# One layer of cross-attention and expert feed-forward on one core: head and transition in another order, wider tail stores, one load of small inputs

## The chip, the cores and the metric

The kernel runs on one core of a Trainium2 chip. The metric is the device time of one execution in microseconds. The core's engines are TensorE (PE: matmuls and transposes; weight loads are PEld), VectorE (DVE), ScalarE (ACT), GpSimd (POOL) and SyncE (SP). DMAs are issued by SP, ACT and POOL, each on a queue of its own (q1, q10, q0), and run on the core's 16 DMA engines.

## What is computed

Sixteen batches of 100 queries attend to 1444 keys each; then every one of the 1600 tokens goes through two of eight experts. Cut to what matters:

```python
def xattn(input, memory, mask, w_input, dot_scale):
    att = einsum('bqd,od->bqo', input, w_input) \
        + einsum('bqd,bkd->bqk', input * dot_scale, memory) - 1e30 * mask[:, None, :]
    return einsum('bqk,bkd->bqd', softmax(att), memory)

def moe(x):                      # 8 experts, F = 512, top 2 by softmax(x @ W_router.T)
    ...                          # the two gates are scaled to sum to 1
    y_e = (silu(x @ wg_e.T) * (x @ wu_e.T)) @ wd_e.T
    return sum over the two chosen experts of gate_e * y_e

x = x + tanh(g_xattn) * xattn(layernorm(x), ctx, mask, w_input, dot_scale)   # x [16, 100, 128]
x = x + tanh(g_ffn) * moe(layernorm(x))                                      # ctx [16, 1444, 128]
```

## The kernel before

**Attention.** One step per batch b. TensorE computes the scores of b (`score`), transposes the probabilities of b-1 (`transpose_probs`), transposes the keys of b+1 (`transpose_ctx`), and multiplies the transposed probabilities of b-1 with its keys in three groups (`attend`). In between come the transposed normalised rows of b-2 (`transpose_xn2`), its router logits (`route`) and, every second step, running counts of tokens per expert (`ranks`). ScalarE moves PSUM results to SBUF (`evict_ctxT`, `copy_qT`, `copy_probsT`, `copy_xn2T`), takes exponentials and rounds expert weights; VectorE adds the mask and takes the maximum (`masked_max`), finds the top two experts, and places tokens (`choose`, `place`, `gate_pair`); GpSimd normalises rows (`normalise1`, `normalise2`) and scatters each token's row, twice, into the DRAM table `slots` by expert (`scatter`). SyncE loads keys, masks and weights.

**The head.** The masks of the first two batches are put into PSUM by matmuls (`add_mask`): the 16 mask rows are scaled by -1e30, split into a high and a low part, and a row is picked by a matmul with `select`, three pieces of columns twice. The same scaled rows go to DRAM, from where later batches' masks are loaded as broadcasts (`load_mask`). Five small inputs are loaded one by one by ScalarE.

**The transition and the tiles.** 32 tiles of 128 gathered rows follow, each of one expert (`tile_step` on each engine): transpose the rows (`transpose_rows`), `gate_up` (six matmuls into two banks), `transpose_hidden`, `down`. Tile 0 starts while the attention ends. Tiles 0 to 7 (EARLY) hold rows of the first ten batches; tile 8 and later need tables that VectorE makes when all tokens are counted (`tile_runs`, `tile_tables`), all scatters landed, and the end of each expert's region overwritten with empty rows (`clear_tail`: 128 rows of `slots` from `tail_row` on, six by SyncE, two by ScalarE). Each tile's output is scattered to the DRAM table `results` (`scatter_result`).

**The end.** When all results are stored, SyncE and ScalarE load both results of every token in four cuts each, VectorE adds them in eight additions (`add_results`), and SyncE stores four cuts of the output.

The order on each engine is the order in which the code issues its instructions; semaphores tie the engines together. Batches count from 0, so the last step is b = 15.

## Time and profile before

| | |
|---|---|
| median of 3 timed runs | 278.25 us (278.02 to 280.96) |
| profiled execution | 282.35 us, its span 280.3 us |
| mean granted TensorE clock in the span | 0.942 of 2.4 GHz |
| busy: PE, PEld | 243.7 us (87%), 198.7 us (71%) |
| busy: DVE, ACT, POOL | 144.6 us (52%), 136.7 us (49%), 112.2 us (40%) |
| chain of work that ended last | PE 72%, DMA 8%, issue 5%, DVE 5%, ACT 4%, POOL 3% |

Busy shares are means over stages with different limits, so a stage is read by itself: what its engines do in it, which wait ends last there, and what clock TensorE was granted.

### The profile page before, as it was taken

Reading aid. Unit: us, or ns where it says so; the run is one execution under the profiler, and the core shown is the slowest. Engines: PE = TensorE matmul, PEld = TensorE weight load, DVE = VectorE, ACT = ScalarE, POOL = GpSimd, SP = SyncE. Lnnn points to the kernel's source line nnn. Section 1 sums busy time; section 2 is a strip of 40 time slices with the busy share of each in tenths; the row PEclk is TensorE's granted clock in tenths of the full one; section 3 lists DMA queues with packets and bytes.
Section 4 is the critical chain, followed back from the end, with each engine's and each line's share of the span. In section 5 each row is a group of like instructions: output and inputs, shape, how many; then the busy total and the mean of one; then the engine's idle time right before and its main releaser. Section 6 shows DMA issues by size and latency. Waiting matters only on the chain.

```text
span 280.3 us, 5798 instructions
## 1 busy us (share of the span) xinstructions
PE 243.7 (87%) x1614; PEld 198.7 (71%) x1615; DVE 144.6 (52%) x467; ACT 136.7 (49%) x302; POOL 112.2 (40%) x197
## 2 busy tenths in 40 slices
PE   6799999999999999999979499699999999998100
PEld 5646778877778877777858388588888888887100
DVE  3424666776777777878756338323343343432024
ACT  3405467655557765556736225335554554545000
POOL 3070232365644666436464635334423323324200
PEclk9669999999999999999999979979999999999855
DMA  6873777878878787877822003131111211000164
GB/s 130 223 201 98 187 184 195 208 183 245 222 214 209 210 230 217 214 190 200 309 64 53 22 2 89 55 78 58 49 48 40 58 38 38 25 22 21 41 218 120
DMA packets 17645, 36.49 MB, mean 130 GB/s; under 512 B 3692, under 2 KB 9460, under 8 KB 17620
## 3 DMA queue, kind: packets, MB, share of 16 engines
q1 hardware_dynamic: 13580, 31.36, 42.3%
q0 software_dynamic: 2560, 3.77, 4.4%
q10 hardware_dynamic: 1480, 1.05, 1.2%
q8 instruction: 13, 0.21, 0.3%
q14 instruction: 12, 0.10, 0.1%
HBM read 30.89 MB, written 5.27 MB: 129 GB/s over the span
## 4 chain that ended last, share of the span: by engine, by line
PE 72%; DMA 8%; issue 5%; DVE 5%; ACT 4%; POOL 3%; SPq 1%; POOLq 0%; ACTq 0%; DVEq 0%
PE psum L1046 14%; PE psum L1067 13%; PE psum L1170 9%; PE psum L1022 9%; PE psum L1148 6%; PE psum L1150 5%; PE psum L1149 5%; PE psum L1159 5%; DMA ctx_sb<-in_ctx 3%; DMA ctx_sb<-results 2%; PE psum L1057 2%; ACT probsT L616 2%; DMA results<-y_sb,dest 2%; POOL slots L527 1%; ACT qT L611 1%
## 5 line engine op out<-in xcount | busy, mean ns | idle before, releaser
L583 POOL DMA_INDIRECT results<-y_sb,dest x32 | 30.7, 958 | 57.4 <-DVE dest L948 24.2
L1067 PE MATMUL psum<-ctx_sb,probsT 120*100 120x128 f32 (+1 forms) x384 | 47.8, 275 | 0.0
L959 DVE SCALAR_TENSOR_TENSOR scores<-probs,row_in,psum 128x512 f32<-128x512 f32 x32 | 23.9, 747 | 41.4 <-ACT probs L691 41.3
L1067 PEld LDWEIGHTS psum<-ctx_sb,probsT 120*100 120x100 f32 (+1 forms) x384 | 43.5, 167 | 0.4 <-issue 0.2
L1046 PE MATMUL psum<-ctxT,qT 128*100 128x512 f32 (+1 forms) x96 | 43.5, 591 | 0.0
L527 POOL DMA_INDIRECT slots<-pair_rows,slot_i x32 | 33.5, 1046 | 21.3 <-issue 7.9
L691 ACT ACTIVATE probs<-psum 128x512 f32<-128x512 f32 x32 | 19.1, 597 | 38.1 <-PE psum L1150 38.1
L1170 PE MATMUL psum<-w_down,hidT 128*128 x256 | 35.5, 284 | 0.8 <-ACT y_sb L706 0.6
L782 DVE CUSTOM_DVE_ANT_0 scores<-psum,maskb 100x1444 f32<-100x1444 f32 x16 | 26.6, 1661 | 14.5 <-PE psum L1046 14.5
L1170 PEld LDWEIGHTS psum<-w_down,hidT 128*128 128x128 f32 x256 | 32.7, 200 | 1.2 <-issue 1.2
L1148 PE MATMUL psum<-w_hi,rowT_hi 128*128 x64 | 28.5, 445 | 2.5 <-issue 1.0
L611 ACT ACTIVATE qT<-psum 128x100 f32<-128x100 f32 x16 | 4.1, 254 | 51.4 <-PE psum L1057 44.5
L1046 PEld LDWEIGHTS psum<-ctxT,qT 128*100 128x100 f32 x96 | 15.6, 173 | 18.9 <-issue 18.9
L1022 PE MATMUL psum<-identity,ctx_sb 120*128 120x120 f32 (+1 forms) x192 | 24.1, 277 | 4.0 <-DMA ctx_sb<-in_ctx 1.6
L1150 PE MATMUL psum<-w_hi,rowT_lo 128*128 x64 | 25.7, 401 | 0.0
L1022 PEld LDWEIGHTS psum<-identity,ctx_sb 120*128 120x128 f32 (+1 forms) x192 | 20.8, 146 | 6.9 <-issue 5.1
L1149 PE MATMUL psum<-w_lo,rowT_hi 128*128 x64 | 25.6, 400 | 0.0
L450 POOL TENSOR_SCALAR var<-mv 100x1 f32<-100x1 f32 x16 | 3.7, 228 | 53.4 <-DVE mv L767 53.2
L652 ACT ACTIVATE probs<-scores,negmax 100x1444 f32<-100x1444 f32 x16 | 24.0, 1501 | 0.0
L606 ACT ACTIVATE ctxT<-psum,wi_col,ds_col 128x484 f32<-128x484 f32 (+1 forms) x32 | 22.4, 748 | 2.6 <-PE psum L1022 2.6
L616 ACT ACTIVATE probsT<-psum 120x400 f32<-120x400 f32 (+1 forms) x48 | 20.7, 512 | 3.2 <-PE psum L1057 3.2
L1057 PEld LDWEIGHTS psum<-identity,probs 100*120 100x120 f32 (+1 forms) x192 | 18.7, 156 | 3.3 <-issue 3.3
(138 smaller groups left out, 372.4 us busy)
## 6 DMA issues: line engine op xcount, KB each, us to landing
ctx_sb<-in_ctx SPq DMA_DIRECT2D x16, 720.0 KB
maskb<-mask_scaled SPq DMA_DIRECT2D x14, 564.1 KB
w_raw<-in_w_experts SPq DMA_DIRECT2D x16, 256.0 KB, 5.8
row_in<-slots SPq DMA_DIRECT2D x32, 65.0 KB, 1.9
w_down<-in_w_experts SPq DMA_DIRECT2D x4, 512.0 KB, 7.3
ctx_sb<-results SPq DMA_DIRECT2D x4, 200.0 KB
ctx_sb<-results ACTq DMA_DIRECT2D x4, 200.0 KB
out<-x_all SPq DMA_DIRECT2D x4, 200.0 KB
```

The source lines that it names most:

```text
L527: nc.gpsimd.indirect_dma_start(slots, bass.IndirectOffsetOnAxis(ap=slot_i[:, b, j:j + 1], axis=0), pair_rows[:, b, j, :], None).then_inc(s ...
L583: nc.gpsimd.indirect_dma_start(results, bass.IndirectOffsetOnAxis(ap=dest[:, s:s + 1], axis=0), y_sb[:, s, :], None).then_inc(y_stored[s], 16)
L616: nc.scalar.activation(probsT[0:n, g * GROUP:(g + 1) * GROUP, :], ring_ps[g][0:n, 0:GROUP * Q].rearrange("p (c q) -> p c q", c=GROUP), ACT ...
L782: nc.vector.tensor_tensor_reduce(out=scores[0:Q, :], in0=scores_ps[0:Q, 0:K], in1=maskb[:, b % 2 if b >= MASKED else 1, :], scale=1.0, sca ...
L1022: last = nc.tensor.transpose(ring_ps[g][:, at:at + rows[c]], ctx_sb[0:rows[c], s, c, :], identity[0:rows[c], 0:rows[c]])
L1046: last = nc.tensor.matmul(scores_ps[0:Q, n:n + m], qT[:, b % 2, :], ctxT[:, n:n + m], start=(b >= MASKED), stop=True)
L1057: last = nc.tensor.transpose(ring_ps[g][0:rows[c], at:at + Q], probs[0:Q, starts[c]:starts[c] + rows[c]], identity[0:Q, 0:Q])
L1067: last = nc.tensor.matmul(attn_ps[0:Q, 0:D], probsT[0:rows[c], c, :], ctx_sb[0:rows[c], b % RING, c, :], start=(c == 0), stop=(c == CHUNKS ...
L1148: nc.tensor.matmul(ps, rowT_hi[:, o, :], hi, start=True, stop=False)
L1149: nc.tensor.matmul(ps, rowT_hi[:, o, :], lo, start=False, stop=False)
L1150: last = nc.tensor.matmul(ps, rowT_lo[:, o, :], hi, start=False, stop=True)
L1170: last = nc.tensor.matmul(y_ps, hidT[:, o, c * P:(c + 1) * P], w_down[:, bass.ds(e * F + c * P, P)], start=(c == 0), stop=(c == FC - 1))
```

## The change

- **Head.** The five small inputs come in one array `w_small` (128 x 12), by one DMA. The mask is padded to 3 x 512 columns and loaded a second time as pieces of 512: 32 rows, and its first six rows again on partitions 32 to 37; ScalarE scales all 38 rows into `first_split`, VectorE overwrites the last six with the low part, and one matmul with `select` picks a high and a low row together. Batch 0's three mask matmuls come before its query's transpose. The rows for DRAM are loaded after batch 1's x, scaled and stored after batch 0's eviction; SyncE's wait for that store now stands ahead of the mask of batch 2, the fourth context load and the last x.
- **Attention.** A query is transposed after the first group of `attend`, and copied after the eviction of the keys.
- **Transition.** TensorE's order around the last step and tiles 0 to 3 changes; batch 13's routing moves behind the last scores, and its choice and the placing of batches 12 and 13 behind the last `masked_max`. GpSimd scatters batch 10 in step 15 and each later batch one place later. All eight tail stores are SyncE's; they start when batches 12 and 13 are placed and write 384 rows, three on each partition. GpSimd waits for them ahead of batch 14's scatter; SyncE no longer does ahead of tile 8's load. The tables are made in four parts (tiles 3 to 6 instead of 3 and 4), and tile 8's rows are transposed after tile 6's hidden rows.
- **Widths.** Masks are loaded to 112 partitions; the later x loads, the result loads and the output stores take 96 rows, and 4 rows apart; the four rows of the results are loaded by GpSimd. The last four result stores do not wait for the ones before.

TensorE at the start of the program, before, then changed (L1000 and L1037 are warm-up matmuls; `xn` is the normalised query, `ctx_sb` the keys, `w_hi` and `w_lo` the mask's parts, `ctxT,qT` the scores):

```order
L1000 MATMUL psum<-identity 128x128 x10
L1004 MATMUL psum<-identity,xn 128x100
L1000 MATMUL psum<-identity 128x128 x3
L1022 MATMUL psum<-identity,ctx_sb 128x121 x4
L1022 MATMUL psum<-identity,ctx_sb 128x120 x8
L1032 MATMUL psum<-w_hi,select 100x512
L1033 MATMUL psum<-w_lo,select 100x512
L1032 MATMUL psum<-w_hi,select 100x512
L1033 MATMUL psum<-w_lo,select 100x512
L1032 MATMUL psum<-w_hi,select 100x420
L1033 MATMUL psum<-w_lo,select 100x420
L1046 MATMUL psum<-ctxT,qT 100x512 x2
```

```order
L1037 MATMUL psum<-identity 128x128 x10
L1069 MATMUL psum<-w_hi,select 100x512 x2
L1069 MATMUL psum<-w_hi,select 100x420
L1042 MATMUL psum<-identity,xn 128x100
L1037 MATMUL psum<-identity 128x128 x2
L1059 MATMUL psum<-identity,ctx_sb 128x121 x4
L1059 MATMUL psum<-identity,ctx_sb 128x120 x8
L1082 MATMUL psum<-ctxT,qT 100x512 x2
```

The mask matmuls are three instead of six and moved ahead of the query's transpose and of the keys.

TensorE after the last scores and the probabilities of batch 14, before, then changed (`pair_rows` are normalised rows, `xn2T` their transpose for the router, `row_in` the rows of a tile, `probs` the probabilities of batch 15, `chosen` the counts):

```order
L1067 MATMUL psum<-ctx_sb,probsT 100x128 [waits probsT_done,x2_done]
L1067 MATMUL psum<-ctx_sb,probsT 100x128 x3
L1075 MATMUL psum<-identity,pair_rows 128x100 [waits xn2_done,logits_done]
L1067 MATMUL psum<-ctx_sb,probsT 100x128 [waits probsT_done,x2_done]
L1067 MATMUL psum<-ctx_sb,probsT 100x128 x3
L1081 MATMUL psum<-wr_sb,xn2T 100x8 [waits xn2T_done]
L1067 MATMUL psum<-ctx_sb,probsT 100x128 [waits probsT_done,x2_done]
L1067 MATMUL psum<-ctx_sb,probsT 100x128 x3
L1138 MATMUL psum<-identity,row_in 128x128 [waits row_loaded0,scores_done]
L1057 MATMUL psum<-identity,probs 121x100 [waits probs_done]
```

```order
L1101 MATMUL psum<-ctx_sb,probsT 100x128 [waits probsT_done,x2_done]
L1101 MATMUL psum<-ctx_sb,probsT 100x128 x3
L1101 MATMUL psum<-ctx_sb,probsT 100x128 [waits probsT_done,x2_done]
L1101 MATMUL psum<-ctx_sb,probsT 100x128 x3
L1101 MATMUL psum<-ctx_sb,probsT 100x128 [waits probsT_done]
L1101 MATMUL psum<-ctx_sb,probsT 100x128 x3
L1164 MATMUL psum<-identity,row_in 128x128 [waits row_loaded0,scores_done]
L1109 MATMUL psum<-identity,pair_rows 128x100 [waits xn2_done,logits_done]
L1091 MATMUL psum<-identity,probs 121x100 [waits probs_done]
```

The wait for batch 13's normalised rows moved from the middle of batch 14's attention to behind it and behind the first tile's rows.

GpSimd ahead of the results, before, then changed (the last gates, then the scatters of batches 14 and 15):

```order
L513 TENSOR_SCALAR gate<-gate,tanh_g 100x2 [waits gate_step]
L514 COPY pair_rows<-gate 100x2 [waits gate_step]
L515 TENSOR_TENSOR pair_rows<-gate,ratio 100x2
L527 DMA slots<-pair_rows,slot_i 13952x130 [waits placed,scattered1,last_gates_done]
L527 DMA slots<-pair_rows,slot_i 13952x130
L527 DMA slots<-pair_rows,slot_i 13952x130 [waits placed,scattered1]
```

```order
L532 TENSOR_SCALAR gate<-gate,tanh_g 100x2 [waits gate_step]
L533 COPY pair_rows<-gate 100x2 [waits gate_step]
L534 TENSOR_TENSOR pair_rows<-gate,ratio 100x2
L546 DMA slots<-pair_rows,slot_i 14464x130 [waits scattered1,placed,tails_stored,last_gates_done]
L546 DMA slots<-pair_rows,slot_i 14464x130
L546 DMA slots<-pair_rows,slot_i 14464x130 [waits placed,scattered1]
```

The wait for the tail stores is new here; it left the load of tile 8's rows on SyncE.

The diff, cut to its core:

```diff
-REGION = 1728
+REGION = 1792
...
-SP_TAILS = 6
+TAIL_ROWS = 384
...
             def load_x(g):
                 b0, b1 = X_GROUPS[g]
-                sp.dma_start(x_all[:, b0:b1, :], x[:, b0:b1, :]).then_inc(x_loaded[g], 16)
+                if g < 2:
+                    sp.dma_start(x_all[:, b0:b1, :], x[:, b0:b1, :]).then_inc(x_loaded[g], 16)
+                else:
+                    sp.dma_start(x_all[0:MAIN, b0:b1, :], x[0:MAIN, b0:b1, :]).then_inc(x_loaded[g], 16)
+                    sp.dma_start(x_all[MAIN:Q, b0:b1, :], x[MAIN:Q, b0:b1, :]).then_inc(x_loaded[g], 16)
...
             load_x(0)
-            sp.dma_start(mask_rows, mask).then_inc(mask_raw, 16)
+            sp.dma_start(first_raw[0:LOW, :], pieces[0:LOW, :]).then_inc(first_loaded_mask, 16)
+            sp.dma_start(first_raw[LOW:first_rows, :], pieces[0:MASKED * PIECES, :]).then_inc(first_loaded_mask, 16)
             load_ctx(0)
             load_x(1)
+            sp.dma_start(mask_rows, mask[:, 0:K]).then_inc(mask_raw, 16)
             load_ctx(1)
             load_x(2)
             load_ctx(2)
-            load_ctx(RING - 1)
             sp.wait_ge(mask_stored, 16)
             load_mask(MASKED)
+            load_ctx(RING - 1)
             load_x(3)
...
             def clear_tail(e):
...
-                sp.dma_start(slots[bass.ds(at, P), :], empty[:, :]).then_inc(tails_stored, 16)
+                sp.dma_start(slots[bass.ds(at, TAIL_ROWS), :].rearrange("(p r) d -> p r d", r=SPREAD),
+                             empty[:, :, :]).then_inc(tails_stored, 16)
...
             for b in range(B):
+                if b == B - 1:
+                    pair_landed(0)
+                    scatter(b - 5)
...
-                if b == B - 2:
-                    pair_landed(0)
-                if B - 2 <= b:
-                    scatter(b - 4)
...
-            pair_landed(1)
-            scatter(12)
+            scatter(11)
             root2(B - 2)
             normalise2(B - 2)
             pair_landed(1)
-            scatter(13)
+            scatter(12)
             root2(B - 1)
             normalise2(B - 1)
+            pair_landed(1)
+            scatter(13)
             last_gates()
+            pool.wait_ge(tails_stored, 16 * E)
             pair_landed(1)
             scatter(14)
...
-                if k % 2 == 0:
+                if k % 2 == 0 and k < LOOP_END:
                     wait(pool, y_stored[(k - 1) % YRING], i * 16 + 16 * ((k + YRING - 1) // YRING) if k else 0)
...
+            nc.gpsimd.dma_start(first_sb[MAIN:Q, :, :], last_pairs(0)).then_inc(rest_loaded[0], 16)
+            nc.gpsimd.dma_start(second_sb[MAIN:Q, :, :], last_pairs(1)).then_inc(rest_loaded[1], 16)
...
-                nc.vector.tensor_tensor_reduce(out=scores[0:Q, :], in0=scores_ps[0:Q, 0:K], in1=maskb[:, b % 2 if b >= MASKED else 1, :],
+                nc.vector.tensor_tensor_reduce(out=scores[0:Q, :], in0=scores_ps[0:Q, 0:K], in1=maskb[0:Q, b % 2 if b >= MASKED else 1, :],
...
             def step(b):
                 score(b)
                 if b >= 1:
-                    transpose_probs(b - 1, b + 1 < B)
-                else:
-                    pe.wait_ge(ctxT_act, 1)
-                    transpose_q(1)
+                    transpose_probs(b - 1)
                 if b + 1 < B:
                     transpose_ctx(b + 1)
-                if b == 0:
-                    keep_warm(4)
...
+                if 2 <= b < B - 1:
+                    transpose_xn2(b - 2)
+                if b >= 1:
                     attend(b - 1, 0, 1)
...
+                if b + 1 < B:
+                    transpose_q(b + 1)
...
             keep_warm(10)
+            add_mask(0)
             transpose_q(0)
-            keep_warm(3)
+            keep_warm(2)
             transpose_ctx(0)
...
             pe.wait_ge(scores_done, B)
             transpose_rows(0, 0, first_rowT_ps)
-            transpose_probs(B - 1, False)
-            ranks(LAST - 1)
+            transpose_xn2(B - 3)
+            transpose_probs(B - 1)
+            route(B - 3)
             pe.wait_ge(early_ready, 1)
             pe.wait_ge(w_lo_done, B)
             gate_up(0, 0)
-            attend(B - 1, 0, 2)
+            ranks(LAST - 1)
             pe.wait_ge(probsT_done, B * GROUPS)
             transpose_rows(0, 1)
-            attend(B - 1, 2, GROUPS)
+            attend(B - 1, 0, GROUPS)
```

## Rows read from the trace of the kernel before

**Rows 1.** The page, part 2: 40 slices of 7.0 us; tenths busy, GB/s.
```profile
DMA  6873777878878787877822003131111211000164
GB/s 130 223 201 98 187 184 195 208 183 245 222 214 209 210 230 217 214 190 200 309 64 53 22 2 89 55 78 58 49 48 40 58 38 38 25 22 21 41 218 120
```

**Rows 2.** Busy time of each engine by stage, then clock, DMA share, GB/s.
```profile
0.00:26.40 26.40, 21.61 (x86) 14.66 (x88) 8.29 (x18) 9.15 (x13) 8.37 (x42) 0.81 0.69 173
26.40:141.70 115.30, 113.29 (x833) 90.28 (x833) 83.87 (x289) 71.04 (x147) 54.48 (x94) 1.00 0.77 208
141.70:186.20 44.50, 35.59 (x225) 30.63 (x223) 20.89 (x83) 18.42 (x43) 22.56 (x34) 0.92 0.21 53
186.20:257.00 70.80, 70.36 (x457) 60.96 (x456) 26.25 (x71) 36.92 (x96) 23.93 (x25) 1.00 0.15 42
257.00:280.30 23.30, 2.83 (x20) 2.23 (x20) 5.26 (x8) 1.20 (x4) 2.87 (x3) 0.67 0.36 114
```

**Rows 3.** Timeline, head: start, length, engine, line; in brackets the idle before.
```profile
9.62 2.67 PE L1022 MATMUL psum<-identity,ctx_sb 121*128 121x121 f32 x12 [1.59 <-DMA ctx_sb<-in_ctx]
...
12.22 0.74 PE L1032 MATMUL psum<-w_hi,select 16*100 16x512 f32 x1
...
12.41 0.78 DVE L745 TENSOR_SCALAR ctxT<-psum,ds_col,wi_col 128x480 f32<-128x480 f32 x1 [1.74 <-PE psum L1022]
...
14.88 4.67 PE L1046 MATMUL psum<-ctxT,qT 128*100 128x512 f32 x6
...
21.48 0.78 DVE L745 TENSOR_SCALAR ctxT<-psum,ds_col,wi_col 128x480 f32<-128x480 f32 x1
...
23.73 2.67 PE L1046 MATMUL psum<-ctxT,qT 128*100 128x512 f32 x6
```

**Rows 4.** DMA issues from 0 to 20 us: KB each, us to landing.
```profile
mask_scaled<-w_down ACTq DMA_DIRECT2D x1, 90.2 KB, 8.0
...
gates_in<-in_g_ffn ACTq DMA_DIRECT2D x1, 0.5 KB, 7.8
```

**Rows 5.** DMA queues from 6.5 to 8 us: packets, MB, share of 16 engines.
```profile
q1 hardware_dynamic: 75, 0.11, 24.4%
q10 hardware_dynamic: 211, 0.01, 8.6%
```

**Rows 6.** Timeline of one attention step (b = 14), TensorE and ScalarE.
```profile
133.41 1.27 PE L1057 MATMUL psum<-identity,probs 100*121 100x100 f32 x12
...
134.03 0.25 ACT L611 ACTIVATE qT<-psum 128x100 f32<-128x100 f32 x1 [3.20 <-PE psum L1057]
134.18 1.29 ACT L616 ACTIVATE probsT<-psum 121x400 f32<-121x400 f32 x3
...
134.83 1.43 PE L1022 MATMUL psum<-identity,ctx_sb 121*128 121x121 f32 x12
```

**Rows 7.** TensorE groups, 141.7 to 186.2 us: busy, mean ns, then idle before.
```profile
L1138 PE MATMUL psum<-identity,row_in 128*128 128x128 f32 x10 | 2.9, 292 | 2.1 <-DMA row_in<-slots 2.1
...
L1075 PE MATMUL psum<-identity,pair_rows 100*128 100x100 f32 x3 | 0.8, 278 | 4.4 <-POOL pair_rows L495 4.4
```

**Rows 8.** The chain that ended last, 140 to 183 us: start, length, what.
```profile
176.49 1.73 DMA slots<-empty
...
179.00 1.83 DMA row_in<-slots
```

**Rows 9.** Timeline of SyncE's queue, 134 to 184 us.
```profile
168.04 5.83 SPq L401 DMA_DIRECT2D slots<-empty  x6
```

**Rows 10.** Timeline of GpSimd, 134 to 184 us.
```profile
168.59 1.11 POOL L527 DMA_INDIRECT slots<-pair_rows,slot_i  x1 [3.96 <-DVE slot_i L846]
...
177.30 0.99 POOL L583 DMA_INDIRECT results<-y_sb,dest  x1 [2.23 <-DMA slots<-pair_rows,slot_i]
```

**Rows 11.** Timeline, the end.
```profile
260.88 0.96 POOL L583 DMA_INDIRECT results<-y_sb,dest  x1 [2.10 <-DMA results<-y_sb,dest]
...
272.15 0.69 DVE L979 TENSOR_TENSOR x_all<-x_all,ctx_sb 100x512 f32<-100x512 f32 x1 [2.62 <-DMA ctx_sb<-results]
```

More of the change, by code:

```diff
@@ L78, in build @@
     CUTS = 4
+    MAIN = Q // 16 * 16
+    WIDE = (Q + 15) // 16 * 16
+    PIECES = 3
+    PIECE = mask.shape[1] // PIECES
+    LOW = 32
+    assert PIECE == 512 and K <= PIECES * PIECE and MASKED * PIECES <= LOW
+    SPREAD = TAIL_ROWS // P
+    assert TAIL_ROWS >= (TOKENS - PARTS[-2][1] * Q) + P - 1 and PARTS[-2][1] * Q + TAIL_ROWS <= REGION
     CUT = B // CUTS
@@ L303, in build @@
         second_loaded = [sem(f"second_loaded{m}") for m in range(CUTS)]
+        rest_loaded = [sem(f"rest_loaded{j}") for j in range(2)]
         first_added = sem("first_added")
@@ L408, in _ @@
                     sp.wait_ge(tails_ready, 1)
-                    for e in range(SP_TAILS):
+                    for e in range(E):
                         clear_tail(e)
@@ L928, in _ @@
             statistics1(3)
-            dve.wait_ge(tanh_done, 1)
             for b in range(B):
@@ L941, in tile_step @@
                 n = i * YRING + k
-                if 0 < k and k + 1 < T:
+                if 0 < k and k + 1 < T and k != EARLY - 1:
                     rowT_low(i, k + 1)
@@ L981, in _ @@
             residual(B - 2)
+            statistics2(B - 2)
+            attention_gain(B - 1)
             rowT_low(0, 0, first_rowT_ps)
-            statistics2(B - 2)
+            top_two(B - 3)
+            choose(LAST - 1)
+            place(LAST - 1)
             gate_pair(LAST - 1)
-            place(LAST - 1)
-            attention_gain(B - 1)
+            rowT_low(0, 1)
             over_tiles(dve, tile_step, between)
@@ L1029, in add_mask @@
                 wait(pe, scores_done, b)
-                for n in range(0, K, 512):
-                    m = min(512, K - n)
-                    nc.tensor.matmul(scores_ps[0:Q, n:n + m], select[:, b, :], mask_hi[:, n:n + m], start=True, stop=False)
-                    nc.tensor.matmul(scores_ps[0:Q, n:n + m], select[:, b, :], mask_lo[:, n:n + m], start=False, stop=False)
+                for t, n in enumerate(range(0, K, PIECE)):
+                    m = min(PIECE, K - n)
+                    nc.tensor.matmul(scores_ps[0:Q, n:n + m], select[:, b * PIECES + t, :], first_split[:, 0:m], start=True, stop=False)
             def score(b):
-                if b < MASKED:
+                if 0 < b < MASKED:
                     add_mask(b)
```

218 lines of the change are left out of this document (111 added, 107 removed).

## The prediction

> **What bounds the kernel now.** The stage table comes first [rows 2]. In 26.4 to 141.7 us TensorE is busy 113.29 of 115.30 us at full clock, and in 186.2 to 257 us 70.36 of 70.80 us: in these two stages only less matmul work or the last few idle tenths could help. The other three are where time can be found. The head (0 to 26.4 us) holds 21.61 us of TensorE time at a mean granted clock of 0.81. The transition (141.7 to 186.2 us: last attention step and the first eight tiles) holds 35.59 us of TensorE time in 44.50 us, at 0.92. After 257 us TensorE is done; the end waits for stores, loads and eight additions.
>
> In the head the reader should see what the first scores wait for [rows 3]: the transposes of batch 0's keys start at 9.62 us because their load lands only then; the mask matmuls follow at 12.22 us, the scores at 14.88 us. TensorE was granted 1.2 of its 2.4 GHz here: the first scores take 4.67 us, the second 2.67 us. In the transition TensorE idles 4.4 us in three waits for normalised rows from GpSimd (L1075), and 2.1 us for the ninth tile's rows [rows 7]. Those rows were asked for late because the last tail store, issued by ScalarE, landed at 176.49 + 1.73 us, and SyncE loads them from 179.00 us on [rows 8]. At the end, the last pair of result stores waits for the pair before it, and the additions for the result loads [rows 11].
>
> **What the sum is made against.** The profiled execution took 282.35 us (span 280.3, 2.05 us around it); the median of the timed runs is 278.25 us, 4.1 less. Two stretches of half clock stand in the profile's transition: 0.08 of 44.5 us [rows 2], so about 6.8 us at half clock, a loss of up to 3.4 us. I take it that most runs did without them. The forecast is for a run of the changed kernel, which I expect to lack them too, so it is compared with 282.35 with the 3.4 us in the sum, or with about 278.9 without.
>
> **Head: -6.5 us (-2.9 to -8.5).** Four terms, each to the second scores' end.
> 1. Mask matmuls. Batch 0's three now come ahead of the first transposes, not six after them. The transposes' last third is evicted by 12.41 + 0.78 = 13.19 us, so the scores could start at 13.3 instead of 14.88 [rows 3]: -1.6. What they need is ready sooner too: ScalarE scales 38 x 512 in place of 16 x 1444, and the low part is a product and a subtraction on 6 rows.
> 2. Arrival of batch 0's keys. Five small loads become one. In 6.5 to 8 us SyncE's queue moved 0.11 MB at 24% of the engines while ScalarE's queue handled 211 packets, nearly all tiny [rows 5]; one gate, half a kilobyte, took 7.8 us to land [rows 4]. I estimate that the keys land at 7.6 instead of 9.6 us, one more mask issue ahead of them included: -2.0, between 0 (the small loads were not the cause) and -2.4.
> 3. Clock. With masks, one transpose and two warm-up matmuls between 6 and 8 us TensorE has less idle time ahead of the transposes. If the full clock holds, scores take 2.67 instead of 4.67 us and the twelve transposes 1.43 [rows 6] instead of 2.67 [rows 3], together -3.2; if not, 0. Half: -1.6.
> 4. Batch 1. Three mask matmuls instead of six, and no four warm-up matmuls ahead of them: scores can start when the eviction at 21.48 + 0.78 us is done, at 22.4 instead of 23.73 [rows 3]: -1.3.
>
> What moves behind these is hidden. The masks of the other batches are scaled and stored later, and SyncE waits for that store ahead of the third batch's mask, the fourth context load and the last of x. The store took 8.0 us [rows 4]. If it starts near 11.5 us and takes as long, mask, context and x (about 1.7 MB at some 200 GB/s, [rows 1]) are in by 28 us; their readers come at 26 to 28 us after the gain. That is tight only if the store is no faster; without that cover up to 2 us come back, inside the range.
>
> **Attention: -1.6 us (+0.5 to -2.0).** ScalarE copies the next query (0.25 us) ahead of the probabilities; TensorE's context transposes start 0.15 us after its last probability transpose (133.41 + 1.27 to 134.83) [rows 6]. The query now goes through after the first group of the attention matmuls, so this gap closes. The whole stage idles only 2.0 us [rows 2], which bounds the gain; thirteen steps of 0.12 give 1.6. The copy now stands ahead of the exponentials; these have over 2 us to spare before the next probability transposes, which hides it. Masks on 112 partitions move 12% more bytes, with DMA at a share of 0.77 [rows 2]: nothing.
>
> **Transition: -9.2 us (-4 to -11).** The order now lets TensorE run batch 14's attention and the early rows while GpSimd normalises, and GpSimd normalises batches 14 and 15 each one scatter earlier. Walking the new order through the durations of before, batch 14's rows are ready before TensorE gets to them, so the 4.4 us go; that is sure. The second term is the ninth tile's rows. Tail stores start after the fourteenth batch rather than the last, so SyncE no longer waits for them, nor ScalarE issues two. Eight at 5.83 / 6 = 0.97 us [rows 9] occupy SyncE for 7.8 us from about 150 us; behind them in its queue is only the ninth tile's load, which needs the tables anyway. What is late next is the tables, whose four parts are spread over tiles 3 to 6. I leave the 2.1 us wait as it was, and 1.0 us of register loads. All matmul time at full clock is 35.59 - 3.4 = 32.2, so the stage takes 32.2 + 3.1 = 35.3 instead of 44.5 us: -9.2. The ends: only the 4.4, or nearly all of 8.9 + 3.4.
>
> **End: -2.3 us (-0.5 to -3.5).** The last four result stores no longer wait for each other: the last one's data was ready 0.5 us before it could go, -0.5. Result loads on 96 rows: in the slices of the loads and output stores DMA is busy 0.6 and 0.4 at 218 and 120 GB/s, while in attention it reaches 0.8 and once 309 GB/s [rows 1]. So 100 rows leave engines unused. 1.57 MB at 309 GB/s take 5.1 us, against 7.5 for the 1.64 MB of before at 218: -2.4 if all were transfer, 0 if the rate stays; I take -1.5. The four remaining rows come from GpSimd, about a microsecond of issue each (0.96) [rows 11] and then about 2.2 us to land: near 268.5 us, before the second operand's old 272.15, so the first addition does not wait longer. The output store, -0.3.
>
> The Trainium skill's page "DMA: Bandwidth & Descriptors" (section "Why a DMA increments its semaphore by 16 and not by 1") says that a transfer uses the largest number of engines up to 16 that divides its slowest dimension, ten for 100 rows and sixteen for 96. By that rule the loads would shrink to ten sixteenths, 7.5 to 4.7 us, and the end would give 3.6 instead of 2.3. The 0.6 in rows 1 agrees with ten of sixteen.
>
> **Sum.** 6.5 + 1.6 + 9.2 + 2.3 = 19.6; 282.35 - 19.6 = **262.7 us**. The ends: 282.35 - 25.0 = 257.3, and 282.35 - 6.9 = 275.4.
>
> **Rivals.**
> - *The start stays as it was* (chance 0.18): keys at 9.6 us and half clock through the first scores. For it: a clock once lowered came back only at the end of the first scores. Against it: rows 5. Head -2.9, so 266.3 us.
> - *GpSimd's scatters become the last* (0.10). From batch 14's scatter to the first result store pass 8.7 us [rows 10], and the ninth tile needs all scatters landed. Batch 14's now also waits for the 1.6 MB of tails. If this chain ends 5 us after the tables, the transition gives 4: 267.9 us.
> - *The split loads bring nothing* (0.05): main part and four rows share the engines, and the loads are limited elsewhere. End -0.8, so 264.2 us. The same page's "Rules for kernel authors" advise against splitting a transfer over disjoint partitions, because the parts serialise on the same engines.
> - *Slower than before* (0.04): the tail stores themselves. Three times the bytes, in eight stores of 200 KB. One store of 65 KB took 1.73 us [rows 8], which alone would be 38 GB/s; at that rate the eight end 42 us after 150 us, scatters follow 8.7 us later, and the ninth tile runs some 17 us later than before: about 289 us. It decides from about 46 GB/s downwards, where the end of the stores eats all other gains. Against it: six were issued 0.97 us apart and none piled up, so at least 67 GB/s.
>
> **How the numbers follow.** The forecast's own case holds 0.63, within 258 to 267 us. The first three rivals lie inside one range with it; 8 in 10 are held by 257.5 to 270 us; above it lie the small ends of several terms at once, below it the large ones. A change of 1% (2.8 us) is about what a measurement can tell from none. Faster by over 1%: 0.93; within 1%: 0.03, the low ends all at once; slower: 0.04, the last rival.
>
> **What the new profile would show.** Head: first key transposes near 7.6 us, first scores 2.5 to 2.7 us long, second scores ending near 20 us. Attention: no gap between probability and context transposes. Transition: no wait for normalised rows, one wait of about 2 us for the ninth tile's rows, about 35 us in all. End: DMA share near 0.9 in the result loads, and the first additions ahead of 7 us after the loads are issued. Wrong it would be if SyncE's wait for the mask store, or GpSimd's for the tails, appears in the chain of waits with several microseconds.

## The result and the profile after

The changed kernel takes 269.29 us in the median of ten runs (266.53 to 272.52), the kernel before 279.65 us in ten (278.02 to 282.58): a ratio of 0.9615, interval 0.9564 to 0.9666. That is 10.4 us less. The forecast was 262.7, so 6.6 us of the expected gain did not come. The profiled execution took 267.47 us (span 265.7). The profiled executions of the kernel before (282.35 us) and of rows100 below are slow ones of their kernels, over 1.5% above the fastest; ratios and intervals compare fast executions alone.

First the stage table of the changed kernel, cut at the same events as [rows 2] (end of the second scores; probability transposes of the last attention step; ninth tile's gate products; last hidden transposes). Columns: stretch, length, busy time of TensorE, its weight loads, VectorE, ScalarE, GpSimd, then granted clock, DMA share, GB/s.

```profile
0.00:19.44 19.44, 15.79 (x70) 10.76 (x72) 7.81 (x18) 8.15 (x13) 8.93 (x42) 1.00 0.69 165
19.44:132.15 112.71, 112.67 (x834) 90.45 (x833) 83.46 (x289) 72.58 (x147) 54.42 (x94) 1.00 0.95 234
132.15:168.03 35.88, 31.93 (x224) 27.73 (x223) 20.71 (x83) 17.72 (x43) 21.73 (x33) 0.99 0.30 87
168.03:240.03 72.00, 71.46 (x457) 61.87 (x456) 26.25 (x71) 36.97 (x96) 24.90 (x26) 0.98 0.16 45
240.03:265.70 25.67, 2.83 (x20) 2.22 (x20) 5.27 (x8) 1.19 (x4) 4.05 (x5) 0.61 0.37 104
```

Against [rows 2] the lengths change by -7.0, -2.6, -8.6, +1.2 and +2.4 us, together the 14.6 us between the two spans. Two things stand out. The end, forecast 2.3 us shorter, is 2.4 us longer. And the profiles tell of 14.6 us where the medians tell of 10.4: the clock column differs too. In the head it is 1.00 after and was 0.81 before; how much of that the change causes stays open, as the experiments show. The fourth stage is 1.2 us longer at a clock of 0.98: behind the wait for the ninth tile's rows the changed kernel's profile, too, has a stretch at 1.2 GHz, from about 167 to 171 us.

```profile
166.00:168.00 2.00, 1.48 (x10) 1.32 (x9) 0.29 (x1) 0.28 (x1) 0.96 (x1) 0.82 0.28 65
168.00:170.00 2.00, 2.00 (x7) 1.59 (x6) 0.36 (x2) 0.49 (x2) 0.96 (x1) 0.50 0.35 104
170.00:172.00 2.00, 2.00 (x15) 1.73 (x14) 0.44 (x1) 1.07 (x2) 0.00 (x0) 0.83 0.32 74
```

The head after the change, timeline (start, length, engine, line; in brackets the idle before). It answers to [rows 3].

```profile
8.71 1.45 PE L1059 MATMUL psum<-identity,ctx_sb 121*128 121x121 f32 x12 [0.63 <-DMA ctx_sb<-in_ctx]
...
10.29 0.78 DVE L757 TENSOR_SCALAR ctxT<-psum,small 128x480 f32<-128x480 f32 x1 [4.84 <-PE psum L1059]
...
11.21 2.64 PE L1082 MATMUL psum<-ctxT,qT 128*100 128x512 f32 x6 [1.04 <-DVE ctxT L757]
...
16.80 2.64 PE L1082 MATMUL psum<-ctxT,qT 128*100 128x512 f32 x6
```

Keys land at 8.71 us, scores follow the eviction at once and take 2.64 us.

One attention step (answers to [rows 6]): the context transposes begin where the probability transposes end, 123.91 + 1.25 us.

```profile
123.91 1.25 PE L1091 MATMUL psum<-identity,probs 100*121 100x100 f32 x12
125.16 1.43 PE L1059 MATMUL psum<-identity,ctx_sb 121*128 121x121 f32 x12
```

TensorE's groups from 132.15 to 168.03 us (busy, mean ns, idle before), against [rows 7]: the row transposes still wait 2.2 us, the transposes of normalised rows (L1109) no longer wait.

```profile
L1164 PE MATMUL psum<-identity,row_in 128*128 128x128 f32 x10 | 3.0, 296 | 2.2 <-DMA row_in<-slots 2.2
...
L1109 PE MATMUL psum<-identity,pair_rows 100*128 100x100 f32 x3 | 0.8, 259 | 0.0
```

The chain that ended last, from 240 us on (start, length, what). GpSimd issues the two loads of the four remaining rows; they hold 7.64 us of the chain, and the first addition waits for them.

```profile
244.71 2.23 DMA results<-y_sb,dest
...
247.65 0.63 POOL ctx_sb L616
...
248.39 7.64 DMA ctx_sb<-results
...
256.15 0.70 DVE x_all L1010
```

The main loads ran at a higher share and rate than before, as forecast: the DMA share from 250 to 254 us is 0.97 and 0.99, at 315 and 259 GB/s, where [rows 1] had 0.6 at 218.

```profile
250.00:252.00 2.00, 0.00 (x0) 0.00 (x0) 0.00 (x0) 0.00 (x0) 0.00 (x0) 0.50 0.97 315
252.00:254.00 2.00, 0.00 (x0) 0.00 (x0) 0.00 (x0) 0.00 (x0) 0.00 (x0) 0.50 0.99 259
254.00:256.00 2.00, 0.00 (x0) 0.00 (x0) 0.00 (x0) 0.00 (x0) 0.00 (x0) 0.50 0.24 66
```

So the data was nearly all there by 254.5 us, but VectorE began its first addition only at 256.15 us, as it waited for the last 64 KB.

### The profile page after: what moved, and what is told of

It is laid out like the page before. It is cut to its first block, busy times and chain, and to the rows that moved or that the text cites. A ratio compares the mean times of both kernels' runs of the same rounds, so it can differ in the third digit from the quotient of the medians.

```text
span 265.7 us, 5758 instructions
## 1 busy us (share of the span) xinstructions
PE 234.7 (88%) x1598; PEld 193.0 (73%) x1599; DVE 143.5 (54%) x467; ACT 136.6 (51%) x302; POOL 114.0 (43%) x199
## 4 chain that ended last, share of the span: by engine, by line
PE 81%; DMA 8%; DVE 4%; issue 2%; SPq 1%; ACT 1%; POOL 1%; POOLq 0%; DVEq 0%
PE psum L1101 16%; PE psum L1082 14%; PE psum L1196 10%; PE psum L1059 8%; PE psum L1174 7%; PE psum L1091 6%; PE psum L1176 6%; PE psum L1175 6%; PE psum L1185 5%; DMA ctx_sb<-in_ctx 4%; DMA ctx_sb<-results 3%; PE psum L1164 1%; DVE x_all L1013 1%; DVE x_all L1010 1%; DVE scores L985 1%
## 5 line engine op out<-in xcount | busy, mean ns | idle before, releaser
L1082 PE MATMUL psum<-ctxT,qT 128*100 128x512 f32 (+1 forms) x96 | 41.5, 568 | 1.2 <-DVE ctxT L757 1.0
L1196 PE MATMUL psum<-w_down,hidT 128*128 x256 | 34.6, 279 | 1.8 <-issue 1.2
L1196 PEld LDWEIGHTS psum<-w_down,hidT 128*128 128x128 f32 x256 | 31.3, 193 | 2.5 <-issue 2.5
L1082 PEld LDWEIGHTS psum<-ctxT,qT 128*100 128x100 f32 x96 | 15.0, 166 | 18.6 <-issue 18.6
L627 ACT ACTIVATE ctxT<-psum,small 128x484 f32<-128x484 f32 (+1 forms) x32 | 22.3, 748 | 4.1 <-PE psum L1059 4.0
L1091 PEld LDWEIGHTS psum<-identity,probs 100*120 100x120 f32 (+1 forms) x192 | 19.8, 155 | 5.3 <-issue 5.3
L1059 PE MATMUL psum<-identity,ctx_sb 120*128 120x120 f32 (+1 forms) x192 | 22.9, 269 | 0.8 <-DMA ctx_sb<-in_ctx 0.6
L1059 PEld LDWEIGHTS psum<-identity,ctx_sb 120*128 120x128 f32 (+1 forms) x192 | 19.7, 141 | 4.0 <-DMA ctx_sb<-in_ctx 2.0
L1091 PE MATMUL psum<-identity,probs 100*120 100x100 f32 (+1 forms) x192 | 20.1, 254 | 0.0
```

The source lines that it names most:

```text
L1059: last = nc.tensor.transpose(ring_ps[g][:, at:at + rows[c]], ctx_sb[0:rows[c], s, c, :], identity[0:rows[c], 0:rows[c]])
L1082: last = nc.tensor.matmul(scores_ps[0:Q, n:n + m], qT[:, b % 2, :], ctxT[:, n:n + m], start=(b >= MASKED), stop=True)
L1091: last = nc.tensor.transpose(ring_ps[g][0:rows[c], at:at + Q], probs[0:Q, starts[c]:starts[c] + rows[c]], identity[0:Q, 0:Q])
L1196: last = nc.tensor.matmul(y_ps, hidT[:, o, c * P:(c + 1) * P], w_down[:, bass.ds(e * F + c * P, P)], start=(c == 0), stop=(c == FC - 1))
```

## Experiments

Each is an edit of the changed kernel; the ratio is to the kernel before, run on the same chip (changed kernel: 0.9615). The time "to an addition" counts from the issue of the first result load.

### The end

**rest_first.**

```diff
+            sp.dma_start(first_sb[MAIN:Q, :, :], last_pairs(0)).then_inc(rest_loaded[0], 16)
             for m in range(0, CUTS, 2):
                 sp.dma_start(first_sb[0:MAIN, m * CUT:(m + 1) * CUT, :], pairs(0, m)).then_inc(first_loaded[m], 16)
+            act.dma_start(second_sb[MAIN:Q, :, :], last_pairs(1)).then_inc(rest_loaded[1], 16)
             for m in range(1, CUTS, 2):
                 act.dma_start(first_sb[0:MAIN, m * CUT:(m + 1) * CUT, :], pairs(0, m)).then_inc(first_loaded[m], 16)
...
-            nc.gpsimd.dma_start(first_sb[MAIN:Q, :, :], last_pairs(0)).then_inc(rest_loaded[0], 16)
-            nc.gpsimd.dma_start(second_sb[MAIN:Q, :, :], last_pairs(1)).then_inc(rest_loaded[1], 16)
```

> The changed kernel with the result rows of the last four queries loaded first in the queues of SyncE and ScalarE, ahead of the eight main loads, and no longer by GpSimd behind them. In the changed kernel the first addition begins 9.1 us after the first load is issued (before: 4.4), though DMA is nearly done by then. Theory A (the first addition waits for the four rows, which sit behind 1.5 MB on the same engines): the first addition begins 3.5 to 5 us after the issue, the last is bound by the last main load, and the time falls by 3 to 5 us against the changed kernel. Theory B (the main loads themselves take longer on 96 rows, the four rows only seem last): the first addition comes at 7 us or later and the time falls by less than 1.5 us.

266.93 us, ratio 0.9534 (0.9476 to 0.9592). Timeline of its end:

```profile
247.50 0.31 SPq L438 DMA_DIRECT2D ctx_sb<-results  x1
...
252.44 0.69 DVE L1007 TENSOR_TENSOR x_all<-x_all,ctx_sb 100x512 f32<-100x512 f32 x1 [12.13 <-DMA ctx_sb<-results]
254.51 0.69 DVE L1010 TENSOR_TENSOR x_all<-x_all,ctx_sb 100x512 f32<-100x512 f32 x1 [1.38 <-DMA ctx_sb<-results]
```

The first addition comes 4.9 us after the first issue instead of 9.1; from that issue to the span's end pass 15.8 us instead of 18.7. That is theory A, with 2.9 us just under its lower edge: the four rows waited in the main loads' wake. In the changed kernel their loads took 6.8 us from issue to landing in the median, much as the main loads did (6.5 and 6.7). The median time agrees (-2.4), though its interval overlaps that of the changed kernel. The edit changes the place of these loads and also who issues them; whether GpSimd could have issued them first just as well, no run shows.

**rows100.** Loads and stores on all 100 rows; the four rows' loads, their waits and ScalarE's last store fall away.

```diff
-                sp.dma_start(first_sb[0:MAIN, m * CUT:(m + 1) * CUT, :], pairs(0, m)).then_inc(first_loaded[m], 16)
+                sp.dma_start(first_sb[:, m * CUT:(m + 1) * CUT, :], pairs(0, m)).then_inc(first_loaded[m], 16)
```

> The changed kernel with result loads and output stores on 100 rows again, as before the change; everything else stays. Theory A (the split of the loads cost the end 2.4 us): 2 to 3 us faster than the changed kernel, and from the first result load to the end of the span 15.8 us as before, not 18.7. The prediction's term (the split gains 1.8 us with the output store): 1.5 to 2 us slower. If neither: within 1 us, and the longer end of the profile has another cause.

267.69 us, ratio 0.9522 (0.9469 to 0.9575): 1.6 us faster than the changed kernel, with intervals that just overlap, where the prediction's term makes it slower. To the span's end 16.6 us. Its loads run at the old share (window of the same columns as above), its additions begin 4.5 and 8.5 us after the first issue:

```profile
254.00:256.00 2.00, 0.00 (x0) 0.00 (x0) 0.10 (x1) 0.00 (x0) 0.00 (x0) 0.50 0.62 216
```
```profile
251.40 0.69 SPq L439 DMA_DIRECT2D ctx_sb<-results  x2
...
255.90 0.69 DVE L1000 TENSOR_TENSOR x_all<-x_all,ctx_sb 100x512 f32<-100x512 f32 x1 [11.68 <-DMA ctx_sb<-results]
259.85 0.69 DVE L1003 TENSOR_TENSOR x_all<-x_all,ctx_sb 100x512 f32<-100x512 f32 x1 [3.26 <-DMA ctx_sb<-results]
```

From the first issue to the span's end, then: 18.7 us with the four rows last (18.2 to 18.7 in eight profiles with this end), 15.8 with the four rows first, and without a split 16.6 here but 15.8 in the kernel before, whose span ends at 280.3 us:

```profile
264.45 0.70 SPq L420 DMA_DIRECT2D ctx_sb<-results  x2
```

The order of the split costs 2.4 to 2.9 us. A gain of the split as such is not shown: the two unsplit ends differ by as much as it could be.

**loads_mixed.** rest_first, and the two loads of a cut side by side:

```diff
             for m in range(0, CUTS, 2):
                 sp.dma_start(first_sb[0:MAIN, m * CUT:(m + 1) * CUT, :], pairs(0, m)).then_inc(first_loaded[m], 16)
-            for m in range(0, CUTS, 2):
                 sp.dma_start(second_sb[0:MAIN, m * CUT:(m + 1) * CUT, :], pairs(1, m)).then_inc(second_loaded[m], 16)
```

> The kernel with the four rows' loads first (the run rest_first), and in each queue the two loads of one cut next to each other instead of both cuts' first operands ahead of both cuts' second ones. In rest_first the first addition began 4.9 us after the first load, the second only 2.1 us later, and the other six ran back to back. Theory A (the second operand's place in the queue holds the additions back): the second addition follows within 1 us, and the last ends 1 to 2 us earlier. Theory B (all loads share the engines and land together near 7 us): no change within 0.5 us.

264.23 us, ratio 0.9475 (0.9418 to 0.9532). The second addition now follows the first by 1.0 us (252.40 and 253.40), the last ends 10.7 us after the first issue (rest_first: 11.9), the span 14.55 us after it. This profile agrees with theory A, but the ratio's interval overlaps that of rest_first, and mixed_warm (below), with the same loads, does not repeat it: its second addition follows by 2.1 us, and its span ends 15.6 us after the first issue. In best these are 1.2 and 15.15 us. So the order gains between 0.2 and 1.3 us in three profiles, and its size stays open.

```profile
253.73 0.69 DVE L1005 TENSOR_TENSOR x_all<-x_all,ctx_sb 100x512 f32<-100x512 f32 x1 [11.90 <-DMA ctx_sb<-results]
255.81 0.69 DVE L1008 TENSOR_TENSOR x_all<-x_all,ctx_sb 100x512 f32<-100x512 f32 x1 [1.39 <-DMA ctx_sb<-results]
```

### The head and its clock

**mask_back.** The three mask matmuls behind the key transposes again, and three warm-up matmuls ahead of these instead of two.

```diff
-                if 0 < b < MASKED:
+                if b < MASKED:
                     add_mask(b)
...
-            add_mask(0)
```

> The changed kernel with batch 0's three mask matmuls after the key transposes again (with three warm-up matmuls for two ahead of them), as before the change. By the prediction's first term the matmuls stand in the way of the scores: scores 0.9 to 1.6 us later than the end of the eviction allows. Theory B (the eviction of the transposes, 1.0 us in which TensorE idles, covers them): the scores start within 0.2 us of the end of the eviction and the term is nothing, apart from the clock, which may fall more often as TensorE has 1 us more idle time ahead of the keys.

267.55 us, ratio 0.9578 (0.9518 to 0.9637): not slower, and the intervals overlap. TensorE's timeline shows why:

```profile
8.69 1.45 PE L1059 MATMUL psum<-identity,ctx_sb 121*128 121x121 f32 x12 [0.96 <-DMA ctx_sb<-in_ctx]
10.07 0.89 PE L1069 MATMUL psum<-w_hi,select 38*100 38x512 f32 x3
11.19 2.64 PE L1082 MATMUL psum<-ctxT,qT 128*100 128x512 f32 x6 [0.22 <-DVE ctxT L757]
```

Three mask matmuls take 0.89 us and lie inside the wait for the eviction. Theory B: where they stand is worth nothing at full clock. Six would not have fitted, by an estimate of twice 0.89 us for a wait of 1.1.

**five_loads.** The five loads of before, with the first two (bias and scale) on a semaphore of their own.

```diff
-            act.dma_start(small[:, :], w_small).then_inc(small_loaded, 16)
+            for c0, c1 in ((0, 1), (1, 2), (2, 3), (3, 4), (4, 4 + E)):
+                act.dma_start(small[:, c0:c1], w_small[:, c0:c1], allow_slow_non_contiguous=True).then_inc(scale_loaded if c0 < 2 else small_loaded, 16)
```

> The changed kernel with the small inputs loaded by five loads again instead of one (ScalarE's queue); everything else stays. Theory A (the tiny loads held back the keys of batch 0, as the prediction has it): first key transposes 1 to 2 us later than 8.7 us, second scores end 1 to 2 us later than 19.4 us. Theory B (the keys land when their own 720 KB and what SyncE queued ahead have moved): first key transposes within 0.3 us of 8.7 us and no change in time, unless the later tanh or the scales delay something by up to 1 us.

270.54 us, ratio 0.9646 (0.9592 to 0.9701), inside the changed kernel's interval. Its keys start at 9.51 us. But eight profiles with the changed kernel's own head had them between 8.21 and 9.63, so one profile can't tell 0.8 us from that spread: inconclusive. A delay of 2.0 us would put them at 10.2 us or later, and that is not seen.

**warm_head.** `keep_warm(5)` for `keep_warm(2)` ahead of the key transposes.

> The changed kernel with five instead of two warm-up matmuls ahead of batch 0's key transposes. In runs of the same head the clock stayed at 2.4 GHz where TensorE idled 0 to 1.24 us ahead of these transposes and fell to 1.2 GHz where it idled 1.59 and 1.80 us; the second scores then ended at 17.5 to 20.7 us or at 22.9 to 23.7 us. Theory A (the idle time decides): the mean granted clock of the executions rises, none is at 0.943, and the median falls by 1 to 3 us. Theory B (the clock of the head does not depend on it): clocks spread as before, the median stays within 1 us or rises by up to 1 us, since the keys wait for the warm-up.

267.43 us, ratio 0.9573 (0.9521 to 0.9625). The mean granted clocks of its six executions are 0.955 to 0.957, the times 266.25 to 268.31; the changed kernel's clocks run from 0.939 to 0.967, six of twelve below 0.95. Theory A: the spread closes. The gain in the median, 1.9 us, is as expected, though within the uncertainty of the two ratios, and mixed_warm (below) does not confirm it.

Two profiles of kernels with the same head as the changed one show the other case, the key transposes and first scores at 1.2 GHz: rows100 and late_sooner (below).

```profile
9.26 2.67 PE L1049 MATMUL psum<-identity,ctx_sb 121*128 121x121 f32 x12 [1.80 <-DMA ctx_sb<-in_ctx]
12.97 5.10 PE L1072 MATMUL psum<-ctxT,qT 128*100 128x512 f32 x6 [1.04 <-DVE ctxT L750]
...
21.03 2.64 PE L1072 MATMUL psum<-ctxT,qT 128*100 128x512 f32 x6
```
```profile
9.63 2.67 PE L1057 MATMUL psum<-identity,ctx_sb 121*128 121x121 f32 x12 [1.97 <-DMA ctx_sb<-in_ctx]
13.34 4.00 PE L1080 MATMUL psum<-ctxT,qT 128*100 128x512 f32 x6 [1.04 <-DVE ctxT L757]
...
20.30 2.64 PE L1080 MATMUL psum<-ctxT,qT 128*100 128x512 f32 x6
```

rows100 ends its second scores at 23.67 us, the changed kernel's profile at 19.44. The code of the head is the same: these 4.2 us belong to the execution, not to the change. The keys' later arrival is 0.55 us of them.

### Attention and transition

**query_back.** The query's transpose and copy where they were before the change:

```diff
                 for g in range(GROUPS):
+                    if g == 0 and q_too:
+                        wait(pe, ctxT_act, 2 * b + 3)
+                        transpose_q(b + 2)
...
                 if b + 1 < B:
-                    transpose_q(b + 1)
```

> The changed kernel with the next query's transpose ahead of the probability transposes again, and its copy ahead of theirs on ScalarE, as before the change. In the prediction's term for the attention the gap of 0.15 us a step between probability and context transposes comes back, thirteen times: 1.6 to 2.0 us slower; the profile of the changed kernel shows the stage 2.6 us shorter than before, so up to 2.6. Theory B (the stage got shorter because work moved out of it): no gap, less than 0.5 us.

271.63 us, ratio 0.9723 (0.9671 to 0.9774): 2.3 us slower than the changed kernel. Its step shows the gap, 126.76 + 1.27 to 128.18 us:

```profile
126.67 0.25 PE L1044 MATMUL psum<-identity,xn 100*128 100x100 f32 x1
126.76 1.27 PE L1096 MATMUL psum<-identity,probs 100*121 100x100 f32 x12
128.18 1.43 PE L1061 MATMUL psum<-identity,ctx_sb 121*128 121x121 f32 x12
```

From the second scores to the last step's probability transposes (19.74 to 135.08 us) pass 115.3 us, exactly as in [rows 2]. Theory A, at its larger value.

**tails_late.**

```diff
-                if p == LAST - 1:
-                    nc.vector.tensor_copy(tail_row[:, :], at[:, N, :]).then_inc(tails_ready, 1)
                 if p == LAST:
+                    nc.vector.tensor_copy(tail_row[:, :], at[:, N, :]).then_inc(tails_ready, 1)
```

> The changed kernel with the tails cleared after the last batch's ranks instead of the fourteenth batch's; still eight stores of 384 rows on 128 partitions by SyncE. Theory A (the early start is what keeps the tails hidden): GpSimd, which waits for them ahead of batch 14's scatter, sends that some 8 to 9 us later, the ninth tile's rows come 3 to 5 us later, and so does the end. Theory B (the tables, not the scatters, set the ninth tile's rows even then): less than 1 us.

276.95 us, ratio 0.9919 (0.988 to 0.9958): 7.7 us slower, span 274.7. The chain that ended last, from 152 us on:

```profile
160.71 2.17 DMA slots<-empty
...
169.11 2.40 DMA slots<-pair_rows,slot_i
...
172.37 1.89 DMA row_in<-slots
```

The eight stores leave SyncE from 153.04 us on, 1.1 us apart, and are in at 162.9; the two pairs of scatters behind them are in at 171.5; TensorE then idles 10.5 us for the ninth tile's rows. GpSimd waits 11.7 us for the tails. Theory A, and its price was set too low: the clears, four scatters and the row load follow each other, none beside another. The early start of the tails is worth more than any other single edit here.

**late_sooner.** Late tables after the fourth and fifth tiles, sixth down product ahead of the ninth tile's row transpose.

```diff
...
                 if n == 3:
                     tile_counts(True)
-                if n == 4:
                     tile_runs(True)
-                if n == 5:
+                if n == 4:
                     tile_experts(True)
-                if n == 6:
                     tile_rows(True)
...
```

> The changed kernel with the late tables in two parts (after the fourth and fifth tiles) instead of four, and with the sixth tile's down product ahead of the ninth tile's row transpose on TensorE instead of behind it. In the changed kernel SyncE asks for the ninth tile's rows at 163.8 us in the profile, just when the tables are done, while the last scatter has landed near 161.5 us. Theory A (the tables are last, as the prediction has it): the rows come 1 to 2 us sooner, the wait of 2.2 us goes, and the time falls by 2 to 3 us. Theory B (the scatters follow close behind, or VectorE's tables now delay the tiles themselves): a gain of 1 us or less.

269.04 us, ratio 0.958 (0.951 to 0.965): no difference in the median. Its profile has the head at 1.2 GHz, 3.5 us later than the changed kernel's; counted from there the ninth tile's rows are asked for 1.5 us sooner (165.78 against 163.81 us) and the wait of 2.2 us is gone, but the sixth tile's gate products now wait 0.57 us for VectorE and the ninth tile 0.84 and 0.57 us for the steps behind its row transpose. By the median this is theory B. From the end of the second scores on, however, its profile is 1.7 us shorter (244.6 against 246.3 us), and the clock stays full behind the ninth tile's row transpose. Five of its six executions have mean clocks of 0.944 to 0.953, the sixth 0.964 at 265.31 us; this fits a gain that heads at 1.2 GHz hide, but it does not show it.

**warm_wait.** Eight dummy matmuls into the bank of `gate_ps[0]` just ahead of the ninth tile's row transpose.

> The changed kernel with eight dummy matmuls on TensorE just ahead of the ninth tile's rows, where it idles 2.2 us in the profile and the granted clock then is 1.2 GHz for 3.4 us. Theory A (the idle time is what the fall of the clock follows): full clock through the transition, 1 to 2 us faster than the changed kernel and less spread between executions. Theory B (the clock falls for other reasons, or falls elsewhere instead): no change, within 0.5 us.

268.52 us, ratio 0.9587 (0.9526 to 0.9648): 0.8 us less in the median, not clear of the intervals. In its profile TensorE waits 0.3 us instead of 2.2 and the clock stays full through the transition. The other profiles mostly side with theory A here: the nine in which TensorE waited 2.1 us or more for these rows (changed kernel, rest_first, rows100, five_loads, warm_head, mask_back, query_back, mixed_warm, tails_late) all read 1.2 GHz in or behind the wait; late_sooner and best, where it does not wait for them, do not. Loads_mixed, at 2.0 us without such matmuls, does not either, so idle time alone doesn't decide it. Four of the six executions of warm_wait have mean clocks of 0.963 to 0.965, a level that one of twelve of the changed kernel reaches; one is at 0.939 all the same. So the clock agrees with theory A, and a gain in time is not shown.

### Put together

**best** and **mixed_warm** combine the edits above.

> Put together: the four rows' loads first and the loads of one cut next to each other (loads_mixed), three more warm-up matmuls ahead of the keys (warm_head), late tables in two parts and the sixth down product first (late_sooner). If the gains add: loads_mixed stood at 264.2 us, warm_head takes away the half clock of the head that raised some executions by 2 to 4 us, late_sooner another 2 to 3 us: 261 to 263 us, with less spread. Rival: in the executions where the keys land early the extra warm-up matmuls delay them, and the late gains overlap: 264 us, the same as loads_mixed.

> The run best without its late part: four rows' loads first and loads of one cut together, and three more warm-up matmuls ahead of the keys, but the late tables in four parts and the order of the ninth tile's row transpose as in the changed kernel. It tells what the late part is worth. If late_sooner gains 1 us or more: 264 to 265 us. If it gains nothing: 263 us, as best. In both cases the mean granted clock should lie close together, as in warm_head.

best: 263.12 us (261.88 to 264.13), ratio 0.9403 (0.9356 to 0.9451), below both kernels. mixed_warm: 265.61 us (263.76 to 266.51), ratio 0.9472 (0.9421 to 0.9523), above both of its expected values. The late part gains 2.5 us between the two, the intervals just overlapping; in mixed_warm's profile TensorE waits 2.2 us for the ninth tile's rows and reads 1.2 GHz behind that, in best's neither. Against loads_mixed (264.23 us, ratio 0.9475) the three warm-up matmuls gain nothing in mixed_warm; best's executions lie close, at clocks from 0.969 to 0.972.

## Why the prediction was right and wrong

The 269.3 us lie above the 258 to 267 us of the forecast's own case. Mainly one term did that: the end, which went the other way.

**The end is the step that failed.** It was forecast at -2.3 us and came as +2.4: 4.7 of the 6.6 us that were missing. (The rest: transition 0.6, fourth stage 1.2, and the median 1.8 above the profiled execution, less 1.0 in the attention and 0.5 in the head, which gained more than forecast; time outside the span is 0.3 shorter.) The sentence at fault is the one on the four remaining rows: "about a microsecond of issue each and then about 2.2 us to land", with the conclusion that the first addition does not wait longer. The 2.2 us was the time of a scatter in an otherwise empty DMA; behind 1.57 MB of main loads the two held the chain for 7.6 us, and all eight additions stood behind it. Of the rest of that step, the result store came 0.5 us sooner as forecast, and the DMA share went from 0.6 to 0.97. But the main loads took about 7.4 us, where I took 1.5 less than 7.5. With the order put right, the second addition begins 7.0 us after the first issue in rest_first, 7.7 in the kernel before and 8.5 in rows100: the split loads gain 0.7 to 1.4 us there. The split stores lose 0.6: from the last addition to the end pass 3.9 us instead of the 3.3 of before and of rows100, where I took 0.3 off. So the rival to which I gave 0.05, that the split brings nothing, came nearest for the end, and even it does not hold the cost of the order.

The Trainium skill's rule on the number of engines ("DMA: Bandwidth & Descriptors", section "Why a DMA increments its semaphore by 16 and not by 1") agrees with the shares, 0.57 to 0.64 on 100 rows and 0.97 to 0.99 on 96, but the time did not follow: the estimate from it was 4.7 us for the loads. The same page's "Rules for kernel authors" say that two transfers to disjoint partition halves serialise, as they share the engines, and advise against them. The small part agrees: it had to go first. Whether the split should be left out these runs do not decide, with 15.8 us against 15.8 and 16.6.

**The head: right sum, wrong terms.** -7.0 us came for -6.5, and that the sum came out is in part luck, since this execution had the full clock and others with the same head had not. Late_sooner and rows100, which ran the first scores at 1.2 GHz as [rows 3] did, end their second scores at 22.94 and 23.67 us for 26.40: -3.5 and -2.7, where the three terms without the clock promised -4.9. Term 1: in both, from the keys to the scores 3.71 us instead of 5.26, -1.55 for -1.6; mask_back shows that at full clock the new place of the matmuls has no part in it. Term 2, the keys: 0.0 and -0.4 in this pair and -0.9 in the profile of the changed kernel instead of -2.0; they start anywhere from 8.2 to 9.6 us. Term 4: from the end of the first scores to the end of the second 5.60 us instead of 6.85 in both, -1.25 for -1.3. Term 3, the clock: from the first keys to the end of the second scores pass 10.7 us in the changed kernel's profile, 13.3 and 14.4 in these two, so it is worth 2.6 to 3.7 us. The prediction priced it at 3.2 and took half; the same head ran either way, and whether the change makes the full clock more frequent no run shows.

**The clock is also why profiles promised more than medians.** I compared with one execution that had 1.2 GHz in head and transition, and counted half of the first and all of the second as gone. What failed there is the step "which I expect to lack them too". The head's clock differs between executions of one program. Of the two stretches in the transition the changed kernel's profile still has one, of about 3.4 us, behind its wait of 2.2 us; most of it lies in the fourth stage, whose forecast was no change. Loads_mixed, without it, runs from the ninth tile's row transpose to TensorE's end in 76.7 us instead of 77.8. With the clock taken out of head, transition and fourth stage, the stages give 2.7 to 3.5 + 2.6 + 5.5 - 2.4 = 8.4 to 9.2 us, against 10.4 between the medians. The 1 to 2 us left may be heads at full clock that the changed kernel has more often; how often the kernel before has them no profile shows, and this stays open.

**Attention:** -2.6 instead of -1.6, and beyond the bound of 2.0. query_back gives all of it back, so the mechanism is right. The bound was wrong because it counted only idle time: the query's transpose, standing alone, also made TensorE's modelled busy time longer (113.29 against 112.67 us).

**Transition:** 35.9 us for 35.3. The waits for normalised rows are gone, the one for the ninth tile's rows is 2.2 us as forecast, and the tables, not the scatters, are last: VectorE ends them near 163.1 us, SyncE asks at 163.81, the last scatter was in by 162.1. Without the clock, taken out of both profiles, 5.5 us of 5.8. The rival of GpSimd's scatters was not met, but tails_late shows what held it off.

**What was hidden stayed hidden.** SyncE's wait for the mask store lasted to 17.65 us (store 5.5 us, the prediction took 8) and appears in no chain; tails of 1.6 MB left in 8.3 us.

## What to carry over

When a transfer is split so that its main part fits the engines, issue the remainder first, or let nothing that is urgent wait for it. Before a stretch of low clock is counted as a gain, look whether other executions of the same program have it. Work that clears or prepares memory for a later queue is best tied to the earliest event that knows its place.

## What the runs showed of the hardware

The clock of the head differs between executions of one head. Where it fell to 1.2 GHz, TensorE had idled 1.6 to 2.0 us ahead of the keys (four profiles: the kernel before, rows100, five_loads, late_sooner); in ten profiles with 0 to 1.24 us of idle time there it did not fall. Two of the ten, warm_wait and best, with no idle time there, ran the key transposes in 2.46 and 1.85 us instead of 1.45, though their granted clock reads 1.00 throughout the first 28 us; why stays open. In the transition it read 1.2 GHz in or behind waits of 2.1 to 10.5 us for the ninth tile's rows in nine profiles; it stayed full after a wait of 2.0 us in one, and in three where that wait was 0.3 us or none. The three kernels with five warm-up matmuls ahead of the keys have no execution below a mean clock of 0.955; within one kernel it varies by 0.002 (warm_head), 0.003 (best) and 0.018 (mixed_warm, 0.955 to 0.973).
